# Second-norm finals in pairs at earlier steps, sums in other buffers, gathers of the second group held back, tables and last logits sooner

## The edit

Five things are moved. `final2` does two tiles of the second norm with shared Ln and Exp, after expert tiles 28, 31, 33 and 36, where single ones stood after 29, 31, 32, 33, 35, 36 and 38. Sums 2 and 3 no longer share buffers with 0 (`zplace`), so sum 3 waits for no store, and the diagonals of tiles 13 to 15 go to `mix`. The sync queue has four loads ahead of the first store instead of three. The GpSimd queue keeps the first gather of the second group (number 9, which waits for that group's tables) until scatter 5 is issued; it stood behind scatter 3. `tables(0)` stands ahead of norm 12 on VectorE, and the transposes and logits of tiles 14 and 15 are one expert tile sooner on TensorE and ScalarE.

```diff
@@ -40,7 +40,8 @@
 NX = 2
 WARM = 30
 TOB = (2, 0, 1)
-FINALS = {29: 0, 31: 1, 32: 2, 33: 3, 35: 4, 36: 5, 38: 6}
+FINALS = {28: 0, 31: 2, 33: 4, 36: 6}
+HELD = 5
 EPS = 1e-5
 MAGIC = 12582912.0
 SCRATCH = 8192
@@ -225,8 +226,8 @@
 
         def dcol_of(i, k):
 
-            o = (i - TC) * 256 + k * 128
-            return X1[:, o:o + 128]
+            o = 2048 + (i - TC) * 256 + k * 128
+            return mix[:, o:o + 128]
 
         def gplace(i, k):
 
@@ -238,9 +239,9 @@
 
             if i >= TC:
                 return W[i - TC][:, 4096:6144].bitcast(F32)
-            if i in (4, 6, 8, 10, 12):
+            if i in (2, 4, 6, 8, 10, 12):
                 return X1[:, (i - 2) * 1024:i * 1024].bitcast(F32)
-            return z[(0, 1, 2, 0, None, 1, None, 2, None, 0, None, 1)[i]][:, :]
+            return z[(0, 1, None, 2, None, 0, None, 1, None, 2, None, 0)[i]][:, :]
 
         def rows(i):
 
@@ -336,10 +337,12 @@
             expert(7, range(4, 8))
             for j in range(NG + 2):
                 gather(j)
+            ng = NG + 2
             for j in range(NT):
                 scatter(j)
-                if j + NG + 2 < NT:
-                    gather(j + NG + 2)
+                while ng < min(NT if j >= HELD else EARLY, j + NG + 3):
+                    gather(ng)
+                    ng += 1
                 if j == 2:
                     g.wait_ge(x1_done, TT)
                     g.dma_start(out=bexb[:], in_=bex[:, :]).then_inc(d_bex, 16)
@@ -606,16 +609,15 @@
             ort(13)
             turn(0)
             turn(1)
+            otr(14)
             for j in range(NT):
                 fmm(j)
                 if j + 2 < NT:
                     turn(j + 2)
                 if j == 0:
-                    otr(14)
-                if j == 1:
                     ort(14)
                     otr(15)
-                if j == 2:
+                if j == 1:
                     ort(15)
                 if j == 3:
                     rank(1)
@@ -907,8 +909,8 @@
 
             def combine(i):
                 zt = zplace(i)
-                if i in (3, 5, 7, 9, 11):
-                    v.wait_ge(d_out[{3: 0, 5: 1, 7: 2, 9: 3, 11: 5}[i]], 16)
+                if i in (5, 7, 9, 11):
+                    v.wait_ge(d_out[{5: 0, 7: 1, 9: 3, 11: 5}[i]], 16)
                 if i == 0:
                     v.wait_ge(bia_done, ND)
                 v.wait_ge(d_gb[i % 3], 16 * (i // 3 + 1))
@@ -968,8 +970,8 @@
             norm(11)
             unit(NF + 14)
             unit(NF + 15)
+            tables(0)
             norm(12)
-            tables(0)
             norm(13)
             experts_of(0)
             norm(14)
@@ -1068,6 +1070,20 @@
                 scale_shift(i, mv2, neg2, rs2, nm2)
                 s.activation(out=zplace(i), in_=zplace(i) if i < TC else pr[TOB[i - TC]][:, :],
                              func=AF.Identity, scale=rs2[:, i:i + 1], bias=nm2[:, i:i + 1]).then_inc(o_done, 1)
+
+            def final2(i):
+
+                def both(buf, o=0, w=1):
+                    return buf[:, i * w + o:i * w + o + w + 1:w]
+
+                s.wait_ge(ln2_done, i + 2)
+                step(s.activation(out=both(lnv), in_=both(mv2, 1, 2), func=AF.Ln, bias=eps[:, 0:1]))
+                step(s.activation(out=both(rs2), in_=both(lnv), func=AF.Exp, scale=-0.5))
+                for k in (i, i + 1):
+                    step(s.activation(out=nm2[:, k:k + 1], in_=neg2[:, k:k + 1], func=AF.Identity,
+                                      scale=rs2[:, k:k + 1]))
+                    s.activation(out=zplace(k), in_=zplace(k), func=AF.Identity,
+                                 scale=rs2[:, k:k + 1], bias=nm2[:, k:k + 1]).then_inc(o_done, 1)
 
             def ex(grp):
                 n = (TA, TB)[grp] * 8
@@ -1131,19 +1147,22 @@
             xcopy(0)
             apply(15)
             xcopy(1)
+            x1t(14)
             for j in range(NT):
                 ysb(j)
                 if j + 2 < NT:
                     xcopy(j + 2)
-                if j < 2:
-                    x1t(14 + j)
+                if j == 0:
+                    x1t(15)
                 if j == 6:
                     ex(1)
                 if j in (8, 17):
                     gtc((j - 8) // 9)
                 if j in FINALS:
-                    final(FINALS[j])
-            for i in range(len(FINALS), TT):
+                    final2(FINALS[j])
+            final2(8)
+            final2(10)
+            for i in range(12, TT):
                 final(i)
 
         @block.sync
@@ -1183,12 +1202,12 @@
                 sy.dma_start(out=out[i * 128:(i + 1) * 128, :],
                              in_=zplace(i)).then_inc(d_out[i] if i < ND else d_outT, 16)
 
-            for i in range(3):
+            for i in range(4):
                 load(i)
-            for i in range(TC - 3):
-                load(i + 3)
+            for i in range(TC - 4):
+                load(i + 4)
                 store(i)
-            for i in range(TC - 3, TT):
+            for i in range(TC - 4, TT):
                 store(i)
             for i in range(TC):
                 sy.wait_ge(d_out[i], 16)
```

## The program it belongs to

```python
def _L0_attn_ref(x, Wk, Wv, Wr, Wo, time_decay, time_first):
    k = jnp.einsum('bsd,ed->bse', x, Wk)
    v = jnp.einsum('bsd,ed->bse', x, Wv)
    r = jax.nn.sigmoid(jnp.einsum('bsd,ed->bse', x, Wr))
    ...
    def step(state, kv_t):
        wkv = state + eu * kv_t
        return (decay * state + kv_t, wkv)
    ...
    return jnp.einsum('bsd,ed->bse', out, Wo)      # out = r * wkv

def _L0_ffn_ref(x, W_experts, b_experts, W_router, b_router):
    # 8 experts, the best 2 of each row, weighted by the softmax
    ...
    expert_out = jnp.einsum('bsd,eod->bseo', x, W_experts) + b_experts
    return jnp.einsum('bseo,bse->bso', expert_out, router_weights)

x = _layernorm(x + _L0_attn_ref(x, ...))
x = _layernorm(x + _L0_ffn_ref(x, ...))
```

## The kernel as it stood

| what | value |
|---|---|
| time, median of 3 runs | 497.71 us (494.47 to 549.2) |
| profiled execution, its own time | 491.15 us |
| its span, slowest core | 489.5 us |
| TensorE busy | 428.3 us (88%) |
| VectorE busy | 273.6 us (56%) |
| ScalarE busy | 240.6 us (49%) |
| first expert matmul starts | 269.29 us |
| VectorE starts the sums of tiles 0, 1, 2 | 392.67, 397.27, 401.86 us |
| VectorE starts the sums of tiles 3, 4, 5, 6 | 419.57, 424.44, 438.88, 444.90 us |
| VectorE starts the sums of tiles 11 and 12 | 468.41, 473.00 us |
| last scatter issued | 450.84 us |
| DMA engines busy in the last eleven slices of 12.2 us | 3, 3, 7, 6, 5, 8, 8, 8, 8, 8, 4 tenths |

### One profiled run, no edit

How to read it: one execution, slowest core, us unless ns; L and a number is a source line. 1 busy time by engine, 2 the same in 40 slices (tenths; PEclk the granted TensorE clock), 3 DMA queues, 4 the chain that set the end, 5 groups by cost and what they waited for, 6 DMA issues and landing times.

```text
span 489.4 us, 9014 instructions; the slowest of 8 cores (483.0 to 489.5 us)
## 1 busy us (share of the span) xinstructions
PE 428.3 (88%) x2543; PEld 220.1 (45%) x2543; DVE 273.6 (56%) x565; ACT 240.6 (49%) x390; POOL 140.6 (29%) x205
## 2 busy tenths in 40 slices
PE   7779999999999999989777989799999999969140
PEld 2335555555555555555434544344444455533010
DVE  0347777667687666788846256123313380708894
ACT  1235444555356656555435634244443446845536
POOL 8990000000600101132151331544444454412200
PEclk9889999999999999999889999899999999997665
DMA  7999999990799846569997330533343765888884
GB/s 102 167 160 171 161 162 169 182 150 3 147 193 222 205 149 161 131 123 176 184 176 225 108 111 6 188 117 107 123 126 113 225 207 149 199 237 261 242 300 182
DMA packets 34364, 79.79 MB, mean 163 GB/s; under 512 B 4616, under 2 KB 6664, under 8 KB 34320
## 3 DMA queue, kind: packets, MB, share of 16 engines
q0 software_dynamic: 23440, 51.43, 54.8%
q1 hardware_dynamic: 10880, 27.80, 17.2%
HBM read 85.80 MB, written 22.81 MB: 222 GB/s over the span
## 4 chain that ended last, share of the span: by engine, by line
PE 64%; DVE 15%; DMA 9%; issue 5%; ACT 4%; POOL 1%; DVEq 1%; ACTq 0%; SPq 0%; POOLq 0%
PE psP L371 26%; PE pr L480 23%; PE psY L392 7%; DMA gb<-y_d 4%; DMA W<-xh 4%; PE psX L457 3%; DVE bns L685 2%; PE pr L392 2%; DVE bns L686 2%; DVE xr L652 1%; DVE st L671 1%; PE psT L405 1%; DVE X L917 1%; DVE X L915 1%; PE psB L514 1%
## 5 line engine op out<-in xcount | busy, mean ns | idle before, releaser
L371 PE MATMUL psP<-W 128*128 128x384 bf16 (+1 forms) x960 | 174.8, 342 | 9.3 <-DMA W<-xh 4.7
L480 PE MATMUL pr<-W,xsT 128*128 x624 | 146.3, 387 | 4.3 <-issue 1.8
L371 PEld LDWEIGHTS psP<-W 128*128 128x128 bf16 x960 | 93.7, 99 | 84.5 <-issue 16.7
L480 PEld LDWEIGHTS pr<-W,xsT 128*128 128x128 bf16 x624 | 60.2, 99 | 79.4 <-issue 18.8
L263 POOL DMA_DIRECT2D W<-we x64 | 34.3, 662 | 186.9 <-PE psP L371 186.7
L1064 ACT CAST yb<-pr 128x1024 bf16<-128x1024 f32 x39 | 39.4, 1010 | 87.6 <-PE pr L480 35.3
L1030 ACT ACTIVATE th<-psP 128x384 f32<-128x384 f32 (+1 forms) x40 | 20.4, 510 | 90.8 <-PE psP L371 90.8
L287 POOL DMA_INDIRECT y_d<-yb,ri x39 | 38.6, 989 | 86.1 <-ACT yb L1064 68.9
L281 POOL DMA_INDIRECT xg<-x_d,gi x39 | 39.1, 1002 | 40.4 <-issue 15.9
L392 PE MATMUL psY<-wob,X 128*128 128x512 bf16 x208 | 47.2, 380 | 0.0
L652 DVE TENSOR_TENSOR X<-psB,X 128x512 bf16<-128x512 f32 x13 | 9.0, 692 | 57.2 <-PE psR L514 57.2
(11 more groups left out here) (174 smaller groups left out, 384.9 us busy)
## 6 DMA issues: line engine op xcount, KB each, us to landing
W<-we POOLq DMA_DIRECT2D x64, 256.0 KB, 10.8
xr<-xt SPq DMA_DIRECT2D x16, 512.0 KB, 6.8
W<-wp POOLq DMA_DIRECT2D x24, 256.0 KB, 28.4
gb<-y_d SPq DMA_DIRECT2D x9, 512.0 KB
x_d<-X SPq DMA_DIRECT2D x16, 256.0 KB, 5.2
out<-z SPq DMA_DIRECT2D x8, 512.0 KB, 6.5
W<-xh POOLq DMA_DIRECT2D x16, 192.0 KB, 37.1
out<-X SPq DMA_DIRECT2D x5, 512.0 KB, 5.2
```

The source lines that it names most:

```text
L371: ins = t.matmul(psP[n % 4][:, 0:CHUNKS[c][1] * 128], wcol(ec, kind, dc), xcol(c, dc), start=(dc == 0), stop=(dc == DC - 1))
L480: ins = t.matmul(ps[:, h * 512:(h + 1) * 512], xsT[j % NX][:, dc * 128:(dc + 1) * 128], W[dc][:, bass.ds(col + 512 if h else col, 512)], s ...
```

## On the chip

The edit saved 3.2% of the run time.

| kernel | median | runs | ratio to before, 95% interval |
|---|---|---|---|
| before | 496.09 us | 4 | 1 |
| changed | 479.34 us (478.35 to 480.54) | 4 | 0.9683 [0.9619, 0.9747] |

The profiled execution took 478.97 us with a span of 477.4 us, where the one before took 491.15 us with 489.5.

The account below looks back on a forecast made before the run. VectorE's late sums, delayed by waits for a store and a load, were taken to set the end, with TensorE's third sum as floor. 10 + 4 less 1 gave 13 us off 497.7, so 484.5 us, range 476 to 493.

Parts of the forecast that it names:

- The side: Whole kernel: faster by over 2% at 0.64, within 2% at 0.29, slower at 0.07.
- 4 and 10 less 1: Whole kernel: 4 us sooner from the middle on, 10 from VectorE's waits, less 1 for pairs holding ScalarE.
- What bounds the end: Last stage: VectorE sets the end, having idled 12.76 us for store 0 and 9.49 for a load behind a store.
- about 10 of the 22 us: VectorE's two waits between sums: about 10 us come back, as loads 7 to 12 still stand behind stores 2 to 8.
- the 407 foretold: Sum 3 on VectorE: with its own place and its load ahead of every store, it can start near 407 us.
- emptier DMA engines: Sync queue: loads issued near 412 us instead of 423 meet less busy DMA engines, so the second wait shrinks.
- the floor: TensorE's third sum ends at 471.5 us after the last scatter; with what follows it allows an end near 479.
- Pairs that cost 1 us: Second norm on ScalarE: paired finals hold it 4 us at a time, a loss of 1 us.
- The held gather worth 2 us for TensorE: GpSimd queue: scatters 4 and 5 escape gather 9's 16 us wait, an eviction its 5.36; 2 us for TensorE.
- the sooner logits under 1.2: Rank matmul on TensorE: earlier logits remove its 1.20 us wait for ranks, partly paid back by evictions moved ahead.
- Tables ahead of norm 12, about 2 us: End of first stage: tables(0) fits VectorE's 2.33 us wait and the logits matmul stops waiting; about 2 us.
- The other side: Pair waits for moments held by a late load, ScalarE stops evicting, last scatter comes later: 500 us; slower 0.07.

Follow-up runs that it names:

- run 6: Changed kernel with the finals single and at their old expert tiles (29, 31, 32, 33, 35, 36, 38) again; 485.31 us, ratio 0.9802.
- the other half: Kernel before with only tables(0) ahead of norm 12, the last logits one expert tile sooner and gather 9 behind scatter 5; 491.97 us, ratio 0.9881.

## Review

### Why the prediction was right, and which steps missed

The forecast was 484.5 us from 497.7, 13 us or 2.7% less (497.7 less 13 is 484.7); measured were 479.34 us from 496.09, a ratio of 0.9683 [0.9619, 0.9747], 15.7 us by the ratio. The side, the range of 476 to 493 and the rough size held. Inside the sum the terms missed in both directions: by the medians over the cores the stretch ahead of the sums gave 6.0 us and the stretch of the sums 5.9, where the forecast had 4 and 10 less 1. That they made up for each other is luck in part.

**The main cause.** The time fell because the sums of the last stage start 6.0 us sooner and take 5.9 us less from the first to the thirteenth (medians over eight cores: 389.3 to 383.3, and 80.9 to 75.0). VectorE's work is the same, 273.6 us in both; its waits between those sums fell from 24.2 to 18.7 us. Of single parts, taken back one at a time, the last logits show above the noise: with them at their old place the ratio was 0.9815 [0.978, 0.9851], 6.5 us worse than the changed kernel. With single finals at the old expert tiles it was 0.9802 [0.9706, 0.9899], 5.9 us worse, with an interval that just overlaps the changed kernel's. In the span of the median core the two are 4.4 and 4.0 us. The new places of the sums are needed too: with the tables, the logits and the held gathers alone, the kernel took 0.9881 of the time before, and VectorE still stood 13.6 to 16.7 us for a store at sum 3 in seven of the eight cores.

**What bounds the end: right, with its steps mis-sized.** The forecast said that VectorE waits first for store 0 and then for a load behind a store, and that the new places and the stores' earlier issue would bring about 10 of the 22 us, since later loads stay behind stores while transfers compete. Sum 3 started at 397.8 us instead of 419.6, even sooner than the 407 foretold. But the waits in the slowest core only fell from 23.6 to 21.0 us and moved to sums 5, 6 and 7, and in the median core from 24.2 to 18.7: 5.5 us, about half of the 10. Places, loads and pairs together brought 6.7 us in the median span alone and 8.6 on top of the other half (484.6 to 476.0); the forecast had 10 less 1. Two sizes were off against each other. Stores 0 and 1 were to go out 5 us sooner and the loads near 412 us; in the median core they went out 10.3 and 15.5 us sooner (401.3 and 403.9), and the load of sum 5 at 401.7. And the loads were to meet emptier DMA engines: from issue to sum it was 7.9 us instead of 12.9 for sum 5 and 13.5 instead of 19.0 for sum 6, but 20.2 against 19.3 for sum 7, where all eight cores now wait. TensorE's three sums, called the floor, are now near: the last of them ends at 466.4 in the median core, 2.4 us after VectorE could be through with sum 12 (459.4 and 4.6), where it ended 5.8 us ahead of that before (470.1, and 471.3 and 4.6). VectorE waits for them in two of eight cores, for 0.57 and 0.41 us; in the others its own queue still sets the end.

**Pairs that cost 1 us: wrong in sign.** The forecast counted them as a loss, because they hold ScalarE 4 us at a time. With single finals at the old expert tiles the span was 4.0 us longer. The forecast had the earlier stores in its 10, but sized too small: a pair brings the second final of the two forward. With single finals store 1 and the load of sum 6 behind it went out at 415.0 and 415.5 us in the median core, with pairs at 403.9 and 404.3. What a pair costs ScalarE alone was not measured.

**The held gather worth 2 us for TensorE, the sooner logits under 1.2: the wrong way round.** The forecast read the 16 us wait of the GpSimd queue and the 5.36 us wait of an eviction behind it as what the hold removes. With the hold undone alone the stretch from the first expert tile to the first bias add was 48.2 us instead of 48.0. With the logits undone and the hold kept it was 51.2; before the change 51.7. The waits of 16 and 5.36 us were read rightly and priced wrongly. Without the hold, and with the sooner logits, the GpSimd queue still waited 12.12 us and the eviction 5.22 us, yet TensorE waited there 1.84 us, for the rows of gather 9, and 1.95 with the hold: that gather comes no sooner than its tables, as the forecast itself said, and the eviction's wait held up nothing on TensorE. What TensorE did lose around the rank matmul were 1.20 us for the ranks and, which the forecast left out, 0.61 for the copy behind them; the sooner logits take both away. In 13 of 32 cores with the late logits the expert tile behind these waits also took 5.1 to 5.4 us, and 3.6 to 3.7 in every core without them. The sooner logits were priced as 1.2 us "partly paid back"; undoing them cost 3.2 of the stretch's 3.7 us, some 0.6 of it only work moved ahead of the stretch. What the hold is worth while the logits are late stays open, 2.9 us in the times of one pair of runs whose intervals overlap.

**Tables ahead of norm 12, about 2 us: right as far as the scatter lets it be seen.** With them behind it again, the first expert matmul came 2.5 us later and the span was 1.9 us longer. Over all ten kernels the first expert matmul stands at 267.7 us (median of seven) with the tables sooner and 269.4 (of three) with them late, 1.7 us.

**The other side, a pair that waits for a late load and holds the evictions, happened at the very end.** ScalarE's first three pairs ran without waiting for moments in all cores; the fourth waited for them 0.9 to 3.6 us in five of eight. In the slowest core the fourth, with two expert tiles left to evict, waited 2.99 us for the moments of tile 7 (whose load took 23.8 us), and the last two evictions ran together at 446.3 us, where TensorE had done the first of the two tiles some 5 us sooner:

```profile
437.59 7.16 PE L483 MATMUL pr<-W,xsT 128*128 x31 [0.43 <-issue]
...
442.59 0.30 ACT L1080 ACTIVATE lnv<-mv,eps 128x2 f32<-128x2 f32 x1 [2.99 <-DVE neg L650]
...
446.33 1.91 ACT L1066 CAST yb<-pr 128x1024 bf16<-128x1024 f32 x2
```

(Timeline of the changed kernel, slowest core.) So the last scatter was issued only 1.6 us sooner in the median core (447.9 to 446.3), though the expert stage had run 6 us ahead; with single finals it went out at 444.3. The forecast's 500 us did not come of it: in the slowest core VectorE had its own sums to do, from sum 7 to the end without a wait.

**What makes the loads take some 20 us** is settled only in part. With the stores of tiles 0 to 7 cut to a quarter of their columns, the sums took 70.1 instead of 75.0 us and the gap before sum 7 fell from 17.2 to 12.8, so stores' bytes are a part of it. The timed ratio, 0.9638 [0.9527, 0.9748], does not show it. Most of the DMA engines' time in that stretch goes to gathers and scatters. The queues of the changed kernel's slowest core (packets, MB, share of the 16 engines' time; q0 is the GpSimd queue, q1 has the sync queue's loads and stores), from 415 to 433 us and from 434 to 452 us:

```profile
q0 software_dynamic: 484, 1.59, 77.2%
q1 hardware_dynamic: 526, 1.34, 20.7%
```

```profile
q1 hardware_dynamic: 1808, 4.59, 77.5%
q0 software_dynamic: 332, 1.07, 15.8%
```

In the first stretch, in which the load of sum 7 is under way, a packet of q0 takes 0.46 us (77.2% of 16 times 18 us, over 484), in the second 0.14; one of q1 takes 0.11 and 0.12. So q1, with the load of sum 7 in it, got a fifth of the engines. With the stores shortened q0 still had 75.5% for 545 packets (0.40 us each) from 412 to 430 us in the same core, so the stores' bytes are not the main reason for the slow packets. Why they are slow in this stretch, no run shows. The Trainium skill, "DMA: Bandwidth & Descriptors", section "Queues, rings and completion order", says that a sequencer's direct transfers share one row of rings in which descriptors are consumed in order, and that each DMA engine takes turns between the rows that have work. By that rule a load issued right behind a store first waits for the store's share and then competes with gathers and scatters. The trace agrees in that the two queues had about as many packets, 484 and 526, while one had 77.2% of the time, and in that a load issued 0.4 us behind a store took 23.8 us, while of the first three, which stood behind no store, the first was issued at 378.3 us and had landed by 383.6.

### What to carry to other kernels

Where a wait is taken away on an engine that is fed by loads, look for the next thing that each load stands behind. Here the wait for a store went from 13 us to none, and 21 us of waits for loads remained in the slowest core. Before you price the end of a wait, see whether the engine that sets the time waits with it: the hold took 8.6 of 12.1 us off the GpSimd queue's waiting for the tables and the 5.2 us that an eviction waited for a scatter, and gave TensorE nothing that shows, while 1.8 us of waits on TensorE itself were worth about 3 us of its stretch. And compare stages by the median over the cores: single cores of one execution lay up to 14 us apart.

### What the runs showed of the hardware

A load of 512 KB that took 5.3 us as the first of its kind took 22.4 and 23.8 us from issue to landing while gathers, scatters and stores ran; the DMA engines were 9 tenths busy and moved 168 GB/s in that slice, 323 GB/s two slices later. The same busy share can move much or little: the packets of gathers and scatters took 0.46 us each in that stretch and 0.14 us right behind it. And TensorE can pay for a short wait twice: behind 1.20 and 0.61 us of waiting the next 16 matmuls took 5.42 us instead of 3.61, with a granted clock of 0.85 over the stretch of 8 us around them, a mean of full speed and half. In other cores with the same two waits the clock stayed at 1.00 and the 16 matmuls took 3.73 us; the slow case was 13 of 32 cores.
